# First expert matmul on two row halves of TensorE, with weights copied per tile by ScalarE

## What was changed

`up` is rewritten for 64-row halves of the array. The 192 contracted rows are three blocks of 64 (KB). Rows 0 to 63 of the array compute hidden columns 0 to 383, rows 64 to 127 compute columns 384 to 767, each into a PSUM bank of its own. The gathered rows are widened by a copy of their first 64 columns, so that three full transposes give each half its blocks. W1 is loaded once per expert into a ring of four, and ScalarE copies it, tile by tile, to one of two fixed buffers that `up` reads. The bias moves to six GELUs of 128 columns. The store and fetch addresses and the gate are computed on GpSimd, VectorE only copies the list. The first expert loads are issued behind the SwiGLU.

```diff
-        xn_dram = nc.dram_tensor("xn_dram", [TOKENS, DIM], F32, kind="Internal").ap()
+        xn_dram = nc.dram_tensor("xn_dram", [TOKENS, DIM + LANE], F32, kind="Internal").ap()
...
+            def load_w1(e):
+                if e:
+                    sp.wait_ge(ew1_ready, 32 * e)
+                for a in range(2):
+                    sp.dma_start(ew1_sb[a * LANE:(a + 1) * LANE, e % W_RING].rearrange("p (k m) -> p k m", k=KB), ew1_v[e, a]).then_inc(ew1_ready, 16)
...
+            sp.wait_ge(down_done, NC)
+            for e in range(W_RING):
+                load_w1(e)
+                load_w2(e)
...
-            for e in range(2, ALL_E):
-                earlier = sp.value_load(table[0:1, ENDS + e - 2:ENDS + e - 1], min_val=1, max_val=TILES)
+            for e in range(W_RING, ALL_E):
+                earlier = sp.value_load(table[0:1, ENDS + e - W_RING:ENDS + e - W_RING + 1], min_val=1, max_val=TILES)
+                sp.wait_ge(w1_copied, earlier)
+                load_w1(e)
                 sp.wait_ge(mm2_done, earlier)
...
             def turn(u, w):
-                for k in range(KC):
-                    last = pe.transpose(ps[0:DC, 4 + u, k * SLOTS:(k + 1) * SLOTS], xg[:, w, k * DC:(k + 1) * DC], ident)
+
+                for k in range(KB):
+                    last = pe.transpose(ps[:, 4, k * SLOTS:(k + 1) * SLOTS], xg[:, w, k * LANE:(k + 2) * LANE], ident)
                 last.then_inc(xt_done, 1)
 
-            def up(u, w, ms):
-                for m in ms:
-                    o = ps[:, 2 * u + m // 4, (m % 4) * SLOTS:(m % 4 + 1) * SLOTS]
-                    mm(o, ew1_sb[w][0:DC, 0, m * 128:(m + 1) * 128], xt[0:DC, u, 0], True, False)
-                    last = mm(o, ew1_sb[w][:, 1, m * 128:(m + 1) * 128], xt[:, u, 1], False, True)
-                    if m in (3, MC - 1):
-                        last.then_inc(mm1_done, 1)
+            def up(u, w, rounds):
+
+                for r in rounds:
+                    for k in range(KB):
+                        for half in range(2):
+                            rows = lanes(half)
+                            last = mm(ps[:, 2 * u + half, r * SLOTS:(r + 1) * SLOTS], ew1_use[w][rows, (k + half) % KB, r * 128:(r + 1) * 128],
+                                      xt[rows, u, k], k == 0, k == KB - 1)
+                if r == TRIO - 1:
+                    last.then_inc(mm1_done, 1)
...
                             pe.wait_ge(xt_ready, t + 2)
...
+                            pe.wait_ge(w1_copied, t + 2)
+                            make_list(t + AHEAD, ring_pos(j, AHEAD, 2))
+                            u = ring_pos(j, 1, 2)
+                            up(u, ring_pos(j, 1, W1_USE), range(2))
                             e = pe.value_load(table[0:1, bass.ds(t, 1)], min_val=0, max_val=ALL_E - 1)
...
+                            up(u, ring_pos(j, 1, W1_USE), range(2, TRIO))
+                            pe.wait_ge(list_taken, t + AHEAD + 2)
                             w = ring_pos(j, 2, AHEAD)
...
+                            pe.sem_inc(pe_turns, 1)
                             turn(ring_pos(j, 2, 2), w)
...
-                            down(u, e % 2)
-                            up(ring_pos(j, 1, 2), ring_pos(j, 1, W1_RING), range(BEFORE_DOWN, MC))
+                            down(ring_pos(j, 0, 2), e % W_RING)
...
+            def copy_w1(slot, buffer):
+                act.copy(ew1_use[slot][:].rearrange("p k m -> p (k m)"),
+                         ew1_sb[:, bass.ds(buffer, 1)].rearrange("p a m -> p (a m)")).then_inc(w1_copied, 1)
...
+                for m in range(MC):
+                    half, r = divmod(m, TRIO)
+                    act.activation(ht[:, u, m], ps[:, 2 * u + half, r * SLOTS:(r + 1) * SLOTS], ACT.Gelu,
+                                   bias=b1_cols[:, bass.ds(e * MC + m, 1)]).then_inc(ht_ready, 1)
...
                             t = q * STEP + j
-                            u = ring_pos(j, 0, 2)
+                            u, r = ring_pos(j, 0, 2), ring_pos(j, 0, RING)
+                            gelu(t + 1, ring_pos(j, 1, 2), owners[j + 1])
+                            refill_w1(ring_pos(j, 3, W1_USE), owners[j + 3])
                             act.wait_ge(mm2_done, t + 1)
...
+            def read_terms(w, u, done):
+
+                then(done + 1, pool.tensor_tensor(term[:, w], list_sb[:, w], c("keys")[:, u * LIST_W:(u + 1) * LIST_W], ALU.mult))
+                pairs = term[:, w].rearrange("p (k a) -> p k a", a=2)
+                then(done + 2, pool.tensor_tensor(pair_sum[:, w], pairs[:, :, 0], pairs[:, :, 1], ALU.add))
+
+            def read_fetch(w, u, done):
+
+                read_terms(w, u, done)
+                pool.tensor_copy(fetch[:, w:w + 1], pair_sum[:, w, 0:1]).then_inc(fetch_ready, 1)
+
+            def read_meta(u, w, r, done):
+
+                pairs = pair_sum[:, w].rearrange("p (k a) -> p k a", a=2)
+                then(done + 1, pool.tensor_tensor(slot_gate[:, r], pairs[:, :, 0], pairs[:, :, 1], ALU.add))
+                then(done + 2, pool.tensor_tensor(store_f[:, u:u + 1], slot_gate[:, r, 0:1], c("spare")[:, u:u + 1], ALU.add))
+                pool.tensor_copy(store[:, r:r + 1], store_f[:, u:u + 1]).then_inc(meta_ready, 1)
```

More of the change, by code:

```diff
@@ L47 @@
 NB = NC // RB
-W1_RING = 4
-BEFORE_DOWN = 2
+W_RING = 4
+W1_USE = 2
+KB = DIM // LANE
+TRIO = MC // 2
+HID2 = HIDDEN // 2
 RW = GROUPS + ALL_E
@@ L58 @@
               token=NC * 3, tie_e=EXPERTS * EXPERTS, tie_g=GROUPS * GROUPS, steps=MAX_STEPS,
-              tile=1, spare=2, restart=NC * ALL_E, first=TABLE)
+              tile=1, spare=2, keys=2 * LIST_W, restart=NC * ALL_E, first=TABLE)
 AT, _at = {}, 0
@@ L104, in constants @@
     put("spare", PICKS * TOKENS + np.arange(128)[:, None] + SLOTS * np.arange(2)[None, :])
+    keys = np.zeros((128, 2, LIST_W))
+    keys[:] = (1, TC, 0, TOKENS, 1, 1, 1, 0)
+    keys[:, :, 2] = -(PICKS * TOKENS + np.arange(128)[:, None] + SLOTS * np.arange(2)[None, :])
+    put("keys", keys)
     put("restart", np.broadcast_to(np.where(np.arange(NC * ALL_E) % ALL_E == 0, -PICKS, 0) * (np.arange(NC * ALL_E) > 0), (128, NC * ALL_E)))
@@ L149, in vit_moe_program @@
         hn = sb("hn", [TC, NC, DIM + TAIL])
-        xt = sb("xt", [DC + 1, 2, KC, SLOTS])
+        xt = sb("xt", [128, 2, KB, SLOTS])
         stats = sb("stats", [TC, NC, 6])
@@ L163, in vit_moe_program @@
         ones_bf = sb("ones_bf", [TC, TC], BF16)
-        ew1_even, ew2_sb = sb("ew1_even", [DC + 1, KC, HIDDEN]), sb("ew2_sb", [128, 2, MC * DIM])
+        ew1_use = [sb(f"ew1_use{u}", [128, KB, HID2]) for u in range(W1_USE)]
+        b1_t = sb("b1_t", [128, 2, DC])
         patch_w_sb = sb_early("patch_w_sb", [128, CHANNELS, 2, DIM])
@@ L173, in vit_moe_program @@
         base = sb_early("base", [TC, DIM])
+        b1_rows = sb_early("b1_rows", [DC, 2, 128])
         patch_t = sb_early("patch_t", [128, QC, TOKENS])
@@ L208, in vit_moe_program @@
         early.close()
+        ew1_sb = sb("ew1_sb", [128, W_RING, KB * HID2])
+        ew2_sb = sb("ew2_sb", [128, W_RING, MC * DIM])
         idle = sb("idle", [1, 1])
@@ L234, in vit_moe_program @@
         table = sb("table", [1, ENDS + ALL_E], I32)
-        slot_rel = sb("slot_rel", [TC, NC])
+        slot_rel = sb("slot_rel", [TC, 2, NC])
         place = sb("place", [TC, 2, NC, SLOTS], BF16)
@@ L239, in vit_moe_program @@
         list_sb = sb("list_sb", [SLOTS, AHEAD, LIST_W])
-        fetch_f = sb("fetch_f", [SLOTS, AHEAD])
+        term = sb("term", [SLOTS, AHEAD, LIST_W])
+        pair_sum = sb("pair_sum", [SLOTS, AHEAD, LIST_W // 2])
         fetch = sb("fetch", [SLOTS, AHEAD], I32)
-        store_f = sb("store_f", [SLOTS, 2, 2])
+        store_f = sb("store_f", [SLOTS, 2])
         store = sb("store", [SLOTS, RING], I32)
-        gate = sb("gate", [SLOTS, RING])
-        xg = sb("xg", [SLOTS, AHEAD, DIM])
-        ew1_sb = [ew1_even, *(sb(f"ew1_{u}", [DC + 1, KC, HIDDEN]) for u in range(1, W1_RING))]
+        slot_gate = sb("slot_gate", [SLOTS, RING, 2])
+        xg = sb("xg", [SLOTS, AHEAD, DIM + LANE])
         ht = sb("ht", [128, 2, MC, SLOTS])
@@ L264, in vit_moe_program @@
         ld_pixels = [sem(f"ld_pixels{ch}") for ch in range(CHANNELS)]
-        ld_ln, ld_w13, ld_w2, ld_wqk, ld_beta, ld_router, ld_b2 = (sem(n) for n in (
-            "ld_ln", "ld_w13", "ld_w2", "ld_wqk", "ld_beta", "ld_router", "ld_b2"))
+        ld_ln, ld_w13, ld_w2, ld_wqk, ld_beta, ld_router, ld_b2, ld_b1 = (sem(n) for n in (
+            "ld_ln", "ld_w13", "ld_w2", "ld_wqk", "ld_beta", "ld_router", "ld_b2", "ld_b1"))
         var_ready, std_ready = sem("var_ready"), sem("std_ready")
@@ L303, in vit_moe_program @@
         xg_ready = [sem(f"xg_ready{u}") for u in range(AHEAD)]
-        ew1_ready = [sem(f"ew1_ready{u}") for u in range(W1_RING)]
-        ew2_ready = sem("ew2_ready")
+        ew1_ready, ew2_ready, w1_copied = (sem(n) for n in ("ew1_ready", "ew2_ready", "w1_copied"))
```

(195 more changed lines are left out.)

48 lines of the change are left out of this document (18 added, 30 removed).

## What the kernel has to compute

```python
ggates, gidx = _topk_gates(xf @ Wg + bg, 2)           # 2 of 4 groups
egates, eidx = _topk_gates(xf @ We + be, 4)           # 4 of 8 experts in each
combine = gw[:, :, None] * ew                         # 8 picks per token
for g in range(4):
    h = gelu(einsum('nd,edm->enm', xf, W1[g]) + b1[g], exact)   # 192 -> 768
    o = einsum('enm,emd->end', h, W2[g]) + b2[g]                # 768 -> 192
    y += einsum('end,ne->nd', o, combine[:, g])
```

## Where the time went without the edit

| | |
|---|---|
| time, three runs | 580.75, 589.02, 592.79 us (median 589.02) |
| profiled execution | 584.79 us, span 583.0 us |
| granted TensorE clock, mean | 0.926 |
| PE / PEld busy | 522.1 us (90%) / 479.6 us (82%) |
| DVE / ACT / POOL busy | 352.4 / 163.5 / 158.0 us |
| HBM read / written | 78.29 / 7.69 MB |
| stretch 215 to 560 us (the tile loop) | PE busy 337.7 of 345 us, clock 0.98, DMA engines busy 0.77 |

### One profiled run, no edit

How to read it: one execution, slowest core, us unless ns; L and a number is a source line. 1 busy time by engine, 2 the same in 40 slices (tenths; PEclk the granted TensorE clock), 3 DMA queues, 4 the chain that set the end, 5 groups by cost and what they waited for, 6 DMA issues and landing times.

```text
span 583.0 us, 15795 instructions
## 1 busy us (share of the span) xinstructions
PE 522.1 (90%) x5038; PEld 479.6 (82%) x5039; DVE 352.4 (60%) x1093; ACT 163.5 (28%) x367; POOL 158.0 (27%) x165
## 2 busy tenths in 40 slices
PE   3899998788892459999999999999999999979977
PEld 2686485477782349999999999999999999969977
DVE  2546246467846976666666666666666665644665
ACT  1333223446541112222222222222222222212220
POOL 2003000000232213334443343344333433423330
PEclk9999999859956559999999999999999999988998
DMA  9950000000000325687775667877756889997893
GB/s 173 232 131 0 1 2 0 1 3 14 14 13 12 102 56 146 181 241 201 201 197 161 199 189 186 238 182 191 225 163 190 245 249 261 256 242 218 230 274 108
DMA packets 60450, 86.40 MB, mean 148 GB/s; under 512 B 6763, under 2 KB 43854, under 8 KB 60420
## 3 DMA queue, kind: packets, MB, share of 16 engines
q10 hardware_dynamic: 16148, 42.13, 27.2%
q1 hardware_dynamic: 37648, 30.30, 19.5%
q0 software_dynamic: 6624, 13.57, 9.1%
HBM read 78.29 MB, written 7.69 MB: 147 GB/s over the span
## 4 chain that ended last, share of the span: by engine, by line
PE 75%; DMA 10%; DVE 9%; ACT 2%; issue 2%; SPq 1%; DVEq 0%; ACTq 0%
PE ps L461 68%; DMA ew_sb<-in_L_ffn_W_dram 9%; PE ps L799 3%; PE ps L691 2%; DMA pixels<-in_x_dram 2%; DVE place L1534 1%; DVE e_sb L1353 1%; DVE e_max L1351 1%; PE ps L490 1%; ACT e_t L991 1%; SPq L365 0%; ACT e_sb L976 0%; DVE patch_t L330 0%; DVEq L1527 0%; PE ps L637 0%
## 5 line engine op out<-in xcount | busy, mean ns | idle before, releaser
L461 PE MATMUL ps<-xt,ew 96*128 96x128 f32 (+1 forms) x1200 | 148.4, 277 | 3.4 <-DVE xt L1494 2.0
L461 PEld LDWEIGHTS ps<-xt,ew 96*128 96x128 f32 (+1 forms) x1200 | 144.3, 193 | 4.8 <-issue 4.7
L461 PE MATMUL ps<-ew_sb,ht 128*128 x792 | 142.3, 330 | 3.9 <-DMA ew_sb<-in_L_ffn_W_dram 3.9
L461 PEld LDWEIGHTS ps<-ew_sb,ht 128*128 128x128 f32 x792 | 129.5, 193 | 4.4 <-issue 4.4
L1112 POOL DMA_INDIRECT xg<-xn_dram,fetch x70 | 67.0, 958 | 151.9 <-DVE fetch L1547 150.0
L1145 POOL DMA_INDIRECT picks_dram<-o_sb,store x66 | 66.6, 1010 | 84.7 <-ACT o_sb L1060 80.7
L1534 DVE TENSOR_TENSOR place<-slot_rel,cst 98x1024 bf16<-98x1024 f32 x70 | 85.8, 1225 | 2.4
L1060 ACT ACTIVATE o_sb<-ps,gate 128x192 f32<-128x192 f32 x66 | 27.7, 420 | 211.6 <-PE ps L461 208.3
L1540 DVE COPY list_sb<-ps 128x8 f32<-128x8 f32 x70 | 11.6, 166 | 78.5 <-PE ps L461 77.7
L461 PE MATMUL ps<-xt,ew_even 97*128 97x128 f32 (+1 forms) x408 | 53.9, 283 | 1.4 <-DVE xt L1494 1.4
L461 PEld LDWEIGHTS ps<-xt,ew_even 97*128 97x128 f32 (+1 forms) x408 | 51.5, 199 | 1.8 <-DVE xt L1494 1.8
(11 more groups left out here) (233 smaller groups left out, 609.9 us busy)
## 6 DMA issues: line engine op xcount, KB each, us to landing
ew<-in_L_ffn_W_dram ACTq DMA_DIRECT2D x52, 576.0 KB
ew_sb<-in_L_ffn_W_dram SPq DMA_DIRECT2D x32, 576.0 KB, 5.4
ew_even<-in_L_ffn_W_dram ACTq DMA_DIRECT2D x17, 576.0 KB
picks<-picks_dram SPq DMA_DIRECT2D x7, 588.0 KB
pixels<-in_x_dram SPq DMA_DIRECT2D x21, 112.0 KB, 9.7
xg<-xn_dram,fetch POOLq DMA_INDIRECT x70
picks_dram<-o_sb,store POOLq DMA_INDIRECT x66
ew<-in_L_ffn_b_dram ACTq DMA_DIRECT2D x52, 3.0 KB
```

The source lines that it names most:

```text
L461: return pe.matmul(o, lhs, rhs, start=start, stop=stop)
```

## Forecast, written ahead of the run

The prediction took TensorE to bound the tile loop at 5.07 us a tile; -0.67 + 0.17 + 0.12 = -0.38 us a tile, -25 us over 66 tiles, gave 589 - 25 - 1 = 563 us, range 540 to 592.

## Timing with the edit

Slower: a run takes 10.5% more time than it did.

| | before | after |
|---|---|---|
| median of 4 runs | 586.85 us (580.75 to 592.79) | 648.96 us (641.27 to 656.18) |
| ratio | | 1.105, 95% interval 1.088 to 1.123: slower |
| profiled execution / span | 584.79 / 583.0 us | 656.18 / 654.4 us |
| PE / PEld busy | 522.1 / 479.6 us | 539.6 / 473.2 us |
| DVE / ACT / POOL busy | 352.4 / 163.5 / 158.0 us | 293.2 / 278.5 / 297.1 us |

The ratio and its interval leave out the longest run of each kernel, which was over 1.5% above that kernel's fastest.

The account below looks back on a forecast made before the run.

Parts of the forecast that it names:

- The new period of about 4.7 us stays above the other engines: Tile loop: TensorE still sets the pace, with ScalarE at most 4.4 us and GpSimd about 3.8 us a tile.
- GpSimd gets six small operations: GpSimd in each tile: six operations, at most 0.30 us each, beside two DMA issues of 1.0, about 3.8 us.
- milder rival: Tile loop: GpSimd or ScalarE, with waits between steps, sets about 5.1 us, no change; chance 0.22 for within 2%.
- Nine pairs of half-height matmuls: `up` on TensorE: 18 half-height matmuls run side by side in pairs at 0.223 us, 2.00 us instead of 2.67.
- 0.17 for ends and array changes: TensorE in each tile: ends, gaps and changes of array shape were charged 0.17 us.
- The third transpose, 0.12: `turn` on TensorE: one more transpose was charged 0.12 us a tile.
- The strongest way to the other side: `up`: halves do not overlap in float32, `up` costs 4.0 us, time about 682 us; chance 0.16 for slower.
- likely 3.3 us: ScalarE in each tile: six GELUs, a 1152-column copy and the output take at most 4.4 us, likely 3.3.
- W1 once per expert: Weight loads: some 20 MB leave the DMA queues, and with them the one 3.9 us wait for weights.
- The longer start: Before the tile loop: an earlier copy and a GpSimd chain for the first fetch cost about what the W1 saving gains.
- the sum for TensorE: TensorE in each tile: -0.67 + 0.17 + 0.12 = -0.38 us, or -25 us over 66 tiles.

## Looking back

### Why the prediction was wrong

The prediction said 563 us, faster by 4%; the changed kernel took 648.96 us against 586.85, slower by 10.5%. **The main cause of the loss is the address and gate arithmetic that the change moved from VectorE to GpSimd.** Each tile needs six small steps there, mostly dependent, beside two indirect DMA issues. That makes about 6.05 us, and it replaced TensorE's 5.07 us as the period of 66 tiles. Two runs show it from both sides. The kernel before with only this move took 647.07 us beside 582.41. The changed kernel with only this move undone took 557.8 us beside 582.41.

Point by point:

- *The new period of about 4.7 us stays above the other engines; GpSimd gets six small operations, at most 0.30 us each, beside two DMA issues of 1.0: about 3.8 us.* This step failed. The busy time came out right, 3.87 us a tile, though in part by luck: the six steps took 1.57 us together and not 1.8, the two issues 2.30 and not 2.0. The pauses were put at nothing: 0.18 us after each of four dependent steps, 0.80 us between the fetch cast and the gather, about 0.6 us between the store cast and the scatter, 2.04 us a tile in all. With them nothing is left: in 260 us of the loop GpSimd lost 4.0 us to other engines. The trace of the kernel before had such a pause: the fetch cast on VectorE ended at 403.60 us and GpSimd's gather began at 404.42.

```profile
403.45 0.15 DVE L1547 CAST fetch<-fetch_f 128x1 int32<-128x1 f32 x1
...
404.42 0.96 POOL L1112 DMA_INDIRECT xg<-xn_dram,fetch  x1 [1.99 <-DVE fetch L1547]
```

- The prediction named the mechanism as its milder rival, "GpSimd or ScalarE, with waits between their many small steps, setting the period at about today's 5.1 us, which gives no change". It was GpSimd, and the size was 6.05 us. One more such step in each tile, 0.47 us with its pause, raised the time to 672.02 us, in one run.
- Part of GpSimd's busy time is caused by VectorE. A second 98x1024 compare of VectorE in each tile raised the time to 691.11 us, in one run, and there a GpSimd cast of 0.18 us lasted 1.17 us beside the compare. The Trainium skill, page "SBUF — State Buffer", section "Summary: rules for kernel authors", says that when a VectorE operation has two SBUF inputs and a GpSimd operation reads SBUF, the one issued second is fully blocked until the first finishes. The trace agrees: the cast began 0.10 us after the compare and ended 0.05 us after it. The prediction priced GpSimd's steps from rows without such a neighbour. By an estimate from the undisturbed lengths this costs some 0.66 us a tile in the changed kernel; without it 3.21 us busy and 2.04 us of pauses would make 5.25 us, so the pauses alone already undo the gain.
- *Nine pairs of half-height matmuls in `up` at 0.223 us take 2.00 us in place of 2.67, with 0.17 for ends and array changes*: 2.17 forecast, 2.21 measured where TensorE sets the pace. *The third transpose, 0.12*: 0.38 against 0.24, so 0.14. `down` stayed at 1.95. The list went from 0.21 to 0.28, which was not in the sum. The tile period is then 4.82 us against the forecast 4.69 and 5.07 before.
- *"The strongest way to the other side: the halves do not overlap in float32"*: they do. With the same half-height matmuls issued one half after the other, `up` took 3.20 us in place of 2.21 and the kernel 626.08 us in place of 557.8.
- *ScalarE, "likely 3.3 us"*: six GELUs took 1.66 us together, the copy of weights 1.18 and the output 0.42 to 0.46, so about 3.3. With the addresses back on VectorE, TensorE waited nowhere in the tile loop for a GELU or a copy of weights.
- *W1 once per expert*: HBM reads fell from 78.29 to 58.06 MB, as said. With the addresses back on VectorE the kernel gained 24.6 us on the one before. The period explains 66 x (5.07 - 4.82) = 17 us of it. The waits of TensorE for weights and biases in the kernel before, 3.9 and 0.9 us, are gone in that run. The rest was not separated.
- *The longer start "gives about that back"*: it did not show. The two runs that kept the changed kernel's start, the one with a GpSimd step more and the one with the compare doubled, began the first gather at 193.3 and 193.7 us, against 196.3 in the kernel before. Their granted clock from 150 to 185 us was higher (0.84 and 0.88 against 0.73), so how much of this is the clock's is open.

So the sum for TensorE came out nearly as said, but in a kernel that was not the one built: a tile period of 4.82 us against 4.69. That this kernel's 557.8 us lie near the predicted 563 is partly luck, as the period accounts for 17 us of its gain where the prediction had 25.

### What to carry to other kernels

Before work moves to an engine that counts as idle, write down its whole iteration, with the pause after each dependent step and ahead of each DMA issue, and compare that, and not the busy time, with the period. On GpSimd here six tiny steps of about 0.2 us cost over 3 us a tile with their pauses and the compare that ran beside them. A producer that is four tiles ahead hides latency, but not a lower rate. Row halves in alternation paid here (`up` in 2.21 us against 2.67) once every other engine's iteration stayed below the new period.

### What the runs showed of the hardware

- Float32 matmuls of 64 rows, alternating between the two row halves of the array, took 2.21 us for 36 instructions (0.061 us each); one half after the other they took 0.089 us each; matmuls of 96 and 97 rows took 0.111 us each, all with 128 columns streamed and at a granted clock of 1.00, the level of 2.4 GHz.
- An add, multiply or cast on GpSimd on 1 to 8 elements per partition took about 0.18 to 0.22 us when undisturbed, and 0.17 to 0.18 us passed before the next dependent one. In the tile loop a gather's issue began 0.80 us after the end of the cast that made its addresses. The Trainium skill, "GPSIMD Engine Reference", section "3.1 Elementwise — side-by-side cycle accounting", says that an instruction there passes two software dispatch hops. The runs show the durations, not where they come from.
- In the changed kernel, with TensorE pausing for gathers, the mean granted clock was 0.95 from 300 to 560 us; with the addresses back on VectorE and no such pauses it was 1.00 (2.4 GHz) from 225 to 525 us.
